# Second query convolution with two outputs from four products, and with weight sums formed once

## What was changed

The second query convolution forms two neighbouring outputs from four products instead of six. With tokens taken in pairs, four combinations of the input (even minus next even, next odd minus odd, odd plus next even, next even minus odd), each 256 columns long, are multiplied by four weight matrices: the first tap, the last tap, and the sum and the difference that `mix` forms from the three taps. VectorE and GpSimd form the combinations, ScalarE and VectorE split them into high and low part; the query's first convolution is no longer split itself and is handed on in full. VectorE then puts the two outputs together from four results (`outer_parts`, `inner_parts`). An output tile takes 8 weight tiles and 96 products of 256 columns.

The sums and differences of taps are formed once, in the first batch's scan, as 16 jobs of three GpSimd operations, and stored in memory outside the core; both batches load them from there. The first convolution now does the keys first and gives each weight tile to three taps alone, which makes 10 tiles of 8. Two more things change: the first batch's last residual (two VectorE operations for each of four tiles) moves in between the steps of the next batch's first stage, and in that stage an `Exp` of the logarithm becomes a `Tanh` on ScalarE and a multiply-add on GpSimd, with `Exp` moved next to another `Exp`.

```diff
@@ -56,7 +56,7 @@
 N_BC = 2 * G
 N_J = 3 * NT
 N_MAMBA = N_BC + NJ * N_J
-N_QKV, N_C1, N_C2, N_KC2, N_WO = 12, 8, 48, 4, 8
+N_QKV, N_C1, N_C2, N_KC2, N_WO = 12, 10, 64, 4, 8
...
     act.wait_ge(s.bc_loaded, (b + 1) * 80)
-    act.activation(m.ea[:, :], m.alog[:, :], ACT.Exp).then_inc(s.dt_act, 1)
 
     def dt_step(i):
 
         if i == 2:
+            act.activation(m.ea[:, :], m.alog[:, :], ACT.Exp).then_inc(s.dt_act, 1)
             act.wait_ge(s.dt_dve, done + 2)
             act.activation(u, m.dtx[:, 1, :], ACT.Exp).then_inc(s.dt_act, 1)
+            act.activation(rw, m.dtx[:, 1, :], ACT.Tanh, scale=-0.5).then_inc(s.dt_act, 1)
         if i == 4:
             act.wait_ge(s.dt_pool, b * N_DT_POOL + 1)
             act.activation(lw, w, ACT.Ln).then_inc(s.dt_act, 1)
-            act.wait_ge(s.dt_act, b * N_DT_ACT + 3)
-            act.activation(rw, lw, ACT.Exp, scale=-1.0).then_inc(s.dt_act, 1)
         if i == 8:
             act.wait_ge(s.dt_dve, done + 4)
...
     for i in range(N_BC):
         conv_dve(dve, s, m.ps[:, bc_bank(i), :], bc_weight(m, i), bc_tile(m, i), convs + i)
         dt_step(i)
+        if b and 1 <= i <= KX:
+            residual(dve, m, s, b - 1, 1, i - 1)
         if i >= 12:
             g_mask(dve, m, s, b, i - 12)
...
+
+N_MIX = MQ * 2
+WF_C2 = N_MAMBA + N_QKV + N_C1 + N_KC2
+
+
+def mixed_no(job, part):
+    mt, kh = divmod(job, 2)
+    return mt * 4 + part * 2 + kh
+
+
...
             make_hi(act, m, s, o.at, out_no(o) + RING)
+        job = mix_at(b, o, 10)
+        if job and job[1] == 0:
+            act.wait_ge(s.mixed_ready, (job[0] + 1) * TAPS)
+            for part, place in ((0, 2), (1, 1)):
+                act.dma_start(m.mixed[mixed_no(job[0], part)], m.taps[:, job[0] % 2, place, :]).then_inc(s.mixed_stored, 16)
 
     scan_steps(act, b, step)
     for k in range(0, KX, 2):
...
 
+    def mix(job, part):
+
+        g = m.taps[:, job % 2, :, :]
+        if part == 0:
+            pool.wait_ge(s.taps_loaded[job % 2], (job // 2 + 1) * TAPS * 16)
+            ins = pool.tensor_tensor(g[:, 0, :], g[:, 0, :], g[:, 2, :], ALU.add)
+        elif part == 1:
+            pool.wait_ge(s.mixed_ready, job * TAPS + 1)
+            ins = pool.tensor_tensor(g[:, 2, :], g[:, 0, :], g[:, 1, :], ALU.add)
+        else:
+            pool.wait_ge(s.mixed_ready, job * TAPS + 2)
+            ins = pool.tensor_tensor(g[:, 1, :], g[:, 0, :], g[:, 1, :], ALU.subtract)
+        ins.then_inc(s.mixed_ready, 1)
+
     def step(o):
         i = o.k
...
                 weights(o, o.w0 + (17 + 3 * i + n))
         if not (o.last and i >= 7):
             chunk_decay(o, i + 1)
+        job = mix_at(b, o, 4)
+        if job:
+            taps(*job)
 
     scan_steps(sp, b, step)
...
-        self.f = number(eng, b * NF + (i * 2 + MK))
-        self.i = i
+def v_part(m, t, u, lo=0):
+
+    half = m.v_first if t < MQ // 2 else m.v_second
+    at = t % (MQ // 2) * V_COLS + lo * 4 * VT + u * VT
+    return half[:, at:at + VT]
+
+
+def v_all(m, t, lo):
+    half = m.v_first if t < MQ // 2 else m.v_second
+    at = t % (MQ // 2) * V_COLS + lo * 4 * VT
+    return half[:, at:at + 4 * VT]
+
+
+def v_full(m, t, u=None):
+
+    flat = m.qf[:, :, :].rearrange("p i t -> p (i t)")
+    at = t % 4 * 4 * VT
+    return flat[:, at:at + 4 * VT] if u is None else flat[:, at + u * VT:at + (u + 1) * VT]
+
+
+def c2_banks(t):
+
+    return 2 * (t % 2), 2 * (t % 2) + 1, B_V + t % 2
 
 
...
@@ -1710,21 +1803,24 @@
                               m.ident[:, :])
         mm.then_inc(s.vt_mm, 1)
 
-    def conv_q(o, f):
-
-
-        out = m.ps[:, B_CV + f, :]
-        first_n = A_C2 + C2_PER * f
-        for x in range(MQ * TAPS):
-            if x % 4 == 0:
-                tile_split(pe, s, o.at, first_n + x // 4)
-            hi, lo = w_part(m, first_n + x // 4, x % 4)
-            t, k = divmod(x, TAPS)
-            mm = split3(pe, out, hi, lo, padded(m.q1h, t, k), padded(m.q1l, t, k), x == 0, x == MQ * TAPS - 1)
-            if x % 4 == 3:
-                mm.then_inc(s.w_used, 1)
-            if x == 7:
-                norm(o.f + (f - 1), (f - 1) % 2)
+    def conv_q(t):
+
+
+        for x in range(C2_PER):
+            u, kh = divmod(x, 2)
+            n = A_C2 + C2_PER * t + x
+            out = m.ps[:, c2_banks(t)[max(u - 1, 0)], (VT if u == 1 else 0):(T if u == 1 else VT)]
+            tile_split(pe, s, at, n)
+            for k in range(4):
+                kt = 4 * kh + k
+                if t == 0 and u == 0:
+                    pe.wait_ge(s.v_lo, b * MQ + (kt + 1))
+                hi, lo = w_part(m, n, k)
+                mm = split3(pe, out, hi, lo, v_part(m, kt, u), v_part(m, kt, u, 1), kt == 0, kt == MQ - 1)
+            mm.then_inc(s.w_used, 1)
+            if x == 3:
+                norm(row + MK + t - 1, (t - 1) % 2)
+
     def norm(count, parity):
...
-            act.activation((m.nn, m.k_mean)[k][:, :], m.ps[:, (B_QMEAN, B_KMEAN)[k], :], ACT.Copy).then_inc(s.mean_copied, 1)
+
+    def v_high(t):
+
+        act.wait_ge(s.v_dve, b * MQ + (t + 1))
+        act.wait_ge(s.v_pool, b * MQ + (t + 1))
+        act.activation(v_all(m, t, 0), v_full(m, t), ACT.Copy).then_inc(s.v_hi, 1)
+
...
+        act.wait_ge(s.w_used, at.tiles + (A_C1 + i + 1 + RING))
+        t = i - MK
+        if t < 0:
+            act.activation(padded(m.k1h, i, PAD), m.ps[:, i % 4, :], ACT.Identity,
+                           bias=m.att_b[:, MQ + i:MQ + i + 1]).then_inc(s.c1_hi, 1)
+        else:
+            if t >= 2:
+                act.wait_ge(s.v_dve, b * MQ + (t - 1))
+                act.wait_ge(s.v_pool, b * MQ + (t - 1))
+            act.activation(m.q1[:, t % 2, PAD:PAD + T], m.ps[:, i % 4, :], ACT.Identity,
+                           bias=m.att_b[:, t:t + 1]).then_inc(s.q1_ready, 1)
+        make_hi(act, m, s, at, A_C1 + i + RING)
+        if i < 2:
+
+            act.wait_ge(s.mean_mm, b * 2 + (i + 1))
+            act.activation((m.nn, m.k_mean)[i][:, :], m.ps[:, (B_QMEAN, B_KMEAN)[i], :], ACT.Copy).then_inc(s.mean_copied, 1)
+        if t >= 2:
+            v_high(t - 2)
+    for t in (MQ - 2, MQ - 1):
+        v_high(t)
     act.activation(m.causal_r[:, :], m.causal[:, :], ACT.Copy).then_inc(s.mask_ready, 1)
     for v in range(2):
...
+    for i in range(MK):
+        dve.wait_ge(s.c1_hi, b * MK + (i + 1))
+        dve.scalar_tensor_tensor(padded(m.k1l, i, PAD), m.ps[:, i % 4, :], m.att_b[:, MQ + i:MQ + i + 1],
+                                 padded(m.k1h, i, PAD).bitcast(F32), ALU.add, ALU.subtract).then_inc(s.c1_lo, 1)
+
+    def differences(t):
+
+        dve.wait_ge(s.q1_ready, b * MQ + (t + 1))
+        if t >= 4:
+            dve.wait_ge(s.v_lo, b * MQ + (t - 3))
+        even, odd = (m.q1[:, t % 2, k:k + T:2] for k in range(2))
+        next_even, next_odd = (m.q1[:, t % 2, k:k + T:2] for k in range(2, 4))
+        for u, x, y in ((0, even, next_even), (1, next_odd, odd), (3, next_even, odd)):
+            ins = dve.tensor_tensor(v_full(m, t, u), x, y, ALU.subtract)
+        ins.then_inc(s.v_dve, 1)
+
+    def v_low(t):
+
+        dve.wait_ge(s.v_hi, b * MQ + (t + 1))
+        dve.tensor_tensor(v_all(m, t, 1), v_full(m, t), v_all(m, t, 0).bitcast(F32), ALU.subtract
+                          ).then_inc(s.v_lo, 1)
+
+    for t in range(MQ + 3):
+        if t < MQ:
+            differences(t)
...
             dve.wait_ge(s.qsq_ready, count - 1)
         dve.scalar_tensor_tensor(m.qb[:, parity, :], m.ps[:, B_CV + parity, :], m.att_b[:, NF + bias:NF + bias + 1], mean[:, :],
                                  ALU.add, ALU.add).then_inc(s.qb_ready, 1)
+
+    def halves(t):
+        return m.qb[:, t % 2, :].rearrange("p (n two) -> p two n", two=2)
+
+    def outer_parts(t):
+
+        dve.wait_ge(s.w_used, at.tiles + (A_C2 + C2_PER * t + C2_PER // 2 + RING))
+        dve.wait_ge(s.qsq_ready, row + MK + t - 1)
+        dve.scalar_tensor_tensor(halves(t), m.ps[:, c2_banks(t)[0], :].rearrange("p (two n) -> p two n", two=2),
+                                 m.att_b[:, NF + MK + t:NF + MK + t + 1],
+                                 m.k_mean[:, :].rearrange("p (n two) -> p two n", two=2), ALU.add, ALU.add).then_inc(s.half_out, 1)
+
+    def inner_parts(t):
+
+        sums, differences = (m.ps[:, bank, 0:VT] for bank in c2_banks(t)[1:])
+        dve.wait_ge(s.w_used, at.tiles + (A_C2 + C2_PER * t + 6 + RING))
+        dve.wait_ge(s.half_out, (b * MQ + t) * 2 + 1)
+        dve.scalar_tensor_tensor(halves(t), sums.unsqueeze(1).to_broadcast([P, 2, VT]), 0.5, halves(t),
+                                 ALU.mult, ALU.add).then_inc(s.half_out, 1)
+        dve.wait_ge(s.w_used, at.tiles + (A_C2 + C2_PER * (t + 1) + RING))
+        dve.wait_ge(s.half_out, (b * MQ + t) * 2 + 2)
+        dve.scalar_tensor_tensor(m.qb[:, t % 2, 0:T:2], differences, 0.5, m.qb[:, t % 2, 0:T:2], ALU.mult, ALU.add)
+        dve.scalar_tensor_tensor(m.qb[:, t % 2, 1:T:2], differences, -0.5, m.qb[:, t % 2, 1:T:2], ALU.mult, ALU.add
```

(188 more changed lines are left out.)

## The computation

```python
q = _causal_conv1d(_causal_conv1d(q, qc1_w, qc1_b, N_HEADS), qc2_w, qc2_b, 1)
k = _causal_conv1d(_causal_conv1d(k, kc1_w, kc1_b, N_KV), kc2_w, kc2_b, 1)
...
q = q.reshape(B, S, N_HEADS, HEAD_DIM) + 0.5 * k_mean[:, :, None, :]
...
q = _l2norm(q)
k = _l2norm(k) * key_temp
...
q = _rope(q, cos, sin)
```

## Where the time went without the edit

| quantity | value |
|---|---|
| median of three runs | 2757.24 us |
| the profiled execution: its time, its span | 2757.76 us, 2756.0 us |
| TensorE matmul (PE) busy | 2644.8 us, 96% of the span |
| TensorE weight load (PEld) busy | 2109.2 us, 77% |
| VectorE (DVE) busy | 2014.9 us, 73% |
| ScalarE (ACT) busy | 1453.7 us, 53% |
| GpSimd (POOL) busy | 1405.1 us, 51% |
| data moved | 340.57 MB, 124 GB/s |
| products of the second query convolution, one of three kinds (`ps<-q1h,w_lo`) | x384, mean 398 ns each |
| `make_lo` (`w_lo<-raw,w_hi`) on GpSimd | x576, mean 1478 ns each |

### One profiled run, no edit

How to read it: one execution, slowest core, us unless ns; L and a number is a source line. 1 busy time by engine, 2 the same in 40 slices (tenths; PEclk the granted TensorE clock), 3 DMA queues, 4 the chain that set the end, 5 groups by cost and what they waited for, 6 DMA issues and landing times.

```text
span 2756.0 us, 42437 instructions
## 1 busy us (share of the span) xinstructions
PE 2644.8 (96%) x15334; PEld 2109.2 (77%) x15334; DVE 2014.9 (73%) x3060; ACT 1453.7 (53%) x2983; POOL 1405.1 (51%) x1018
## 2 busy tenths in 40 slices
PE   6999999999999899999989999999999998999998
PEld 4788888888887677767867888888888776787686
DVE  4899999999993443354788999999999825423547
ACT  5655555555555442274475555555555554323833
POOL 3566667666760144443355666666666502443532
PEclk9999999999999999999999999999999999999999
DMA  3344444444443322212524444444444442232043
GB/s 104 134 150 149 150 150 149 150 150 149 150 135 121 96 88 84 84 43 88 170 83 152 148 155 148 147 149 155 148 146 149 128 135 86 84 84 84 2 145 119
DMA packets 159182, 340.57 MB, mean 124 GB/s; under 512 B 19200, under 2 KB 20992, under 8 KB 158464
## 3 DMA queue, kind: packets, MB, share of 16 engines
q1 hardware_dynamic: 152064, 327.22, 36.7%
q10 hardware_dynamic: 6912, 10.64, 1.1%
HBM read 334.78 MB, written 3.01 MB: 123 GB/s over the span
## 4 chain that ended last, share of the span: by engine, by line
PE 80%; DVE 12%; ACT 4%; issue 3%; POOL 0%; DMA 0%; ACTq 0%; DVEq 0%
PE ps L337 14%; PE ps L339 13%; PE ps L338 13%; PE ps L1009 4%; PE ps L1031 4%; PE ps L1033 4%; PE ps L1032 4%; PE ps L1421 3%; PE ps L1422 3%; PE ps L997 3%; PE ps L1014 3%; PE ps L985 2%; DVE ps L1209 2%; DVE s_tok L1263 2%; PE ps L1776 1%
## 5 line engine op out<-in xcount | busy, mean ns | idle before, releaser
L454 POOL TENSOR_TENSOR w_lo<-raw,w_hi 128x512 fp32r<-128x512 f32 x576 | 846.4, 1478 | 653.5 <-ACT w_hi L447 652.9
L447 ACT ACTIVATE w_hi<-raw 128x512 fp32r<-128x512 f32 (+1 forms) x688 | 430.4, 627 | 523.1 <-PE ps L339 272.4
L337 PE MATMUL ps<-xl,w_hi 128*128 128x512 f32 x1472 | 597.6, 406 | 19.0 <-DVE BT L645 7.7
L339 PE MATMUL ps<-xh,w_hi 128*128 128x512 f32 x1472 | 577.3, 392 | 0.0
L338 PE MATMUL ps<-xh,w_lo 128*128 128x512 f32 x1472 | 576.0, 391 | 0.0
L1209 DVE TENSOR_TENSOR_SCAN ps<-eL,ident 128x512 f32<-128x512 f32 x256 | 458.4, 1791 | 0.5
L1118 ACT ACTIVATE Xd<-Xk,to_end 128x64 f32<-128x64 f32 x768 | 222.1, 338 | 356.2 <-DVE Xk L1201 356.2
L1321 POOL TENSOR_TENSOR yacc<-yacc,ysq 128x512 f32<-128x512 f32 x112 | 145.0, 1294 | 432.9 <-ACT ysq L1137 432.9
L337 PEld LDWEIGHTS ps<-xl,w_hi 128*128 128x128 f32 x1472 | 277.9, 189 | 83.8 <-issue 11.5
L339 PEld LDWEIGHTS ps<-xh,w_hi 128*128 128x128 f32 x1472 | 277.6, 189 | 61.7
L338 PEld LDWEIGHTS ps<-xh,w_lo 128*128 128x128 f32 x1472 | 278.6, 189 | 56.2 <-issue 3.3
(11 more groups left out here) (237 smaller groups left out, 4790.2 us busy)
## 6 DMA issues: line engine op xcount, KB each, us to landing
raw<-in_wf SPq DMA_DIRECT2D x576, 256.0 KB, 4.1
eL<-step_decay SPq DMA_DIRECT2D x128, 512.0 KB, 4.1
eC<-chunk_decay SPq DMA_DIRECT2D x128, 384.0 KB, 4.5
raw<-in_wi SPq DMA_DIRECT2D x168, 256.0 KB, 2.7
q_scale<-in_q_scales SPq DMA_DIRECT2D x56, 256.0 KB, 3.6
xn<-in_x ACTq DMA_DIRECT2D x2, 1024.0 KB, 6.0
fx<-in_x ACTq DMA_DIRECT2D x2, 1024.0 KB, 4.9
out_x<-xo ACTq DMA_DIRECT2D x8, 256.0 KB, 2.5
```

Of the source, the lines that this page charges most:

```text
L337: pe.matmul(out, hi, xlo, start=first, stop=False)
L339: return pe.matmul(out, hi, xhi, start=False, stop=last)
L447: act.activation(m.w_hi[:, n % RING, :], src, ACT.Copy).then_inc(s.hi_ready, 1)
L454: pool.tensor_tensor(m.w_lo[:, n % RING, :], src, m.w_hi[:, n % RING, :].bitcast(F32), ALU.subtract).then_inc(s.lo_ready, 1)
```

## A guess before measuring

TensorE was taken to set the pace at the second query convolution. 2757 - 73 (shorter products) + 30 (input combinations, later VectorE queue) + 4 (weight sums) - 6 (residual, table loads) was given as 2714 us, range 2684 to 2746.

## Timing with the edit

Run time went up by 0.51%.

The changed kernel took 2771.85 us, the median of five runs (2768.94 to 2772.95), against 2757.24 us before: a ratio of 1.0051, 95% interval 1.0039 to 1.0062. It is slower by about 15 us; 2714 us had been predicted.

A forecast was written before the change was run, and what follows sets the result against it.

The forecast's parts named there:

- The shorter products, 73 us less: Second query convolution: 96 products of 256 columns at 0.125 us replace 72 of 512, saving 4.6 us in each of 16 tiles.
- weight residuals from GpSimd: Second query convolution: eight residuals of 1.30 us on GpSimd, 10.4 us, were to fit in 14 us.
- The way to a slower kernel that the forecast named: Second query convolution: weight loads no longer hidden, 0.245 us a product, 111 us more over 16 tiles; near 2895 us, slower 0.08.
- Combinations of the input and a longer VectorE queue, 30 us back in both batches: Ahead of the convolution: VectorE's differences and residuals cost about 12 us a batch, its later queue about 3 us more.
- Residual moved and table loads dropped, 6 us less: Moving the residual and dropping table loads was to return about 6 us.
- Forming the weight sums in the first scan, 4 us: First batch's scan: 48 GpSimd operations added where VectorE is busy 732 of 800 us; 4 us allowed.
- The extra transfers: First batch's scan: rival raised after the measurement, 20 MB of added transfers slow its loads; 2765 to 2772 us with third buffer.

## Looking back

### Why the prediction was wrong

The main cause: the loads of taps stand in the same queue as the decay rows that the scan needs, and each of 14 of them waited 22.8 us, 318.7 us in all, for stores of an earlier job, because there were only two buffers. Behind them the decay rows came late, and VectorE stood still 58.7 us in the first batch's scan. With a third buffer, and all the work kept, the kernel took 2712.81 us instead of 2771.85 us; so the wait, with all that followed from it, cost 59 us and turned a gain of 44 us into a loss of 15 us.

- *The shorter products, 73 us less: right in mechanism.* The forecast was that a product of 256 columns takes 0.125 us and its weight load stays hidden. The trace shows 0.12 us, and the distance of output tiles fell from 18.54 to 13.16 us, 5.4 us instead of the forecast 4.6 us. That would be 86 us over 16 tiles, but the convolution from first to last product became only 73 us shorter in the two batches. The first output tile of a batch takes back the rest: TensorE waits there 8.5 us for weight residuals from GpSimd, whose load the forecast had called close, but not over. That the total meets the forecast 73 us is thus luck. The way to a slower kernel that the forecast named, load and stream in turn at 0.245 us, did not happen.
- *Combinations of the input and a longer VectorE queue, 30 us back in both batches: right in kind, somewhat too large.* The stretch ahead of the convolution grew by 9.1 and 9.6 us. All of attention gained 50.8 us, where 73 - 30 = 43 us were forecast.
- *Residual moved and table loads dropped, 6 us less: about half.* The stretches that hold them became 1.0 and 2.4 us shorter.
- *Forming the weight sums in the first scan, 4 us: the step that failed.* It cost 69.5 us, which is the 2771.85 us of the changed kernel less the 2702.33 us of one that forms no sums. The forecast counted only GpSimd's operations and VectorE's share of busy time. It did not ask in which queue the tap loads are issued, what each waits for, and what stands behind it. The code showed it: the wait for the stores is in the load program of the scan, and the store is issued by ScalarE six steps of the scan behind the load that filled the buffer, while the next load into that buffer comes at that very step in a queue that otherwise runs ahead. A step takes 722.6 / 64 = 11.3 us, so the 22.8 us of a wait are two steps of lead lost; what is left of it at VectorE is 4.2 us a job.
- *GpSimd's part of that term was too small as well.* With the 48 operations alone, without stores and without the wait, the kernel took 2712.83 us, 10.5 us more than without any of the sums, 0.22 us an operation, where 4 us had been allowed. VectorE's 128 scan operations of the first batch went from 229.3 to 258.4 us in all, the median from 1226 to 2172 ns; that the 10.5 us are all due to them was not tried apart. The Trainium skill, page "SBUF — State Buffer", section "SBUF: two separate sides", says that a VectorE operation with two SBUF inputs and a GpSimd operation that reads SBUF exclude each other for a whole instruction. The trace agrees in kind: this operation reads the decay row and a constant, and lasts 1.2 us at best and nearly 2.5 us at worst in every kernel here, and more often the longer time when GpSimd has more to do (102 of 128 above 1.6 us with the 48 operations alone, 61 of 128 without them).
- *The extra transfers cost nothing.* The complete kernel with three buffers moved 178 GB/s in the scan and took the same 2712.81 us as the one with GpSimd's work alone at 150 GB/s.

Of the 69.5 us, 59 us are thus the queue's wait and 10.5 us GpSimd's operations. With the wait gone the kernel is 1.6% faster than before (ratio 0.9839, 0.9825 to 0.9854), and its 2712.81 us are within 2 us of the forecast 2714 us. That is luck: errors of both signs in the other terms happen to cancel there (attention gained 8 us more than forecast, the small terms 3 us less, and GpSimd's operations cost 6.5 us more). The forecast's own sum, 2757 - 73 + 30 + 4 - 6, is also 2712 us and not 2714 us, which changes nothing in this account.

### What to carry to other kernels

Before work is put "into the gaps" of a stage, look at the queue that issues its transfers: a wait placed in it holds up every later transfer, also those of the stage itself, and a queue that runs two steps ahead loses that lead at the first wait on something that happens late. Count how many steps lie between the last use of a buffer and the next load into it, as the issuing engine sees them and not as the consumer does; if the lead is larger than that gap, add a buffer. When a stage gets longer while TensorE, VectorE and ScalarE all become less busy in it, as here, look for such a wait; the list of the queue's own waits named it.

### What the runs showed of the hardware that was not expected

After such a stop of the load queue, when TensorE had run out of work, its granted clock fell for a moment to its lower level. In the changed kernel (PEclk is the granted clock as a share of full speed):

```profile
core 0: us, PE busy (x) PEld busy (x) DVE busy (x) ACT busy (x) POOL busy (x), PEclk, DMA share, GB/s
344.00:346.00 2.00, 0.07 (x1) 0.00 (x0) 1.71 (x2) 0.00 (x0) 0.00 (x0) 1.00 1.07 375
348.00:350.00 2.00, 2.00 (x6) 1.60 (x6) 1.82 (x7) 0.94 (x2) 2.00 (x3) 0.50 1.02 398
```

TensorE was busy 0.07 of 2 us, and in the stretch from 348 to 350 us it had 0.50 of full clock, that is 1.2 instead of 2.4 GHz. Over the 684 us from 116 us on the granted clock was 0.96 in this kernel and 1.00 in the other three with the change in them. The chain that ended last shows the price at this place (start, length, piece):

```profile
348.58 0.43 PE ps L1075
349.00 0.43 PE ps L1076
349.43 0.43 PE ps L1074
```

Products of 512 columns follow one another 0.43 us apart here, against 0.23 us in the convolution before the change. So the lower clock is part of what the stops cost; how much of the 59 us it makes was not tried apart.

In the same 2 us rows the transfers run at 375 and 398 GB/s. Such a rate is not a mark of the stop: the kernel with three buffers, which does not stop, moved 352 GB/s from 344 to 346 us, with TensorE busy 1.99 of 2 us at full clock:

```profile
344.00:346.00 2.00, 1.99 (x13) 1.49 (x12) 2.00 (x4) 1.59 (x5) 0.88 (x1) 1.00 0.92 352
```
